# Layer norm statistics in two parts at the entries of softmax attention and of the second memory stage

**Profiler page.** One profiled execution on the slowest core, in us unless ns is written; L12 is line 12 of the kernel. 1 busy time (PEld: TensorE's weight loads), 2 busy tenths in 40 slices (PEclk: granted clock), 3 DMA queues, 4 the chain that ended last, 5 costly groups with the idle time before them and its releaser, 6 DMA issues.

```text
span 3359.5 us, 76093 instructions
## 1 busy us (share of the span) xinstructions
PE 3169.7 (94%) x25806; PEld 2385.2 (71%) x25806; DVE 2389.4 (71%) x4409; ACT 1646.0 (49%) x3112; POOL 1060.1 (32%) x1149
## 2 busy tenths in 40 slices
PE   7899999999999999999999999999877999999977
PEld 6688888888888888888888888887765222222225
DVE  6766666666666666666666666667778999999956
ACT  3433333333343333333333433334542899999975
POOL 3444323433342343234333423434443000000005
PEclk9999999999999999999999999998987999999989
DMA  3100000000000000000000000011001011111101
GB/s 119 41 18 18 22 27 20 17 31 17 20 17 31 20 17 21 28 20 17 31 17 20 17 31 20 17 64 39 1 1 24 18 27 27 28 27 25 26 1 51
DMA packets 42713, 87.00 MB, mean 26 GB/s; under 512 B 12480, under 2 KB 17280, under 8 KB 38112
## 3 DMA queue, kind: packets, MB, share of 16 engines
q1 hardware_dynamic: 42016, 83.32, 8.0%
q10 hardware_dynamic: 576, 2.10, 0.2%
HBM read 60.99 MB, written 8.39 MB: 21 GB/s over the span
## 4 chain that ended last, share of the span: by engine, by line
PE 81%; DVE 11%; ACT 3%; issue 2%; POOL 2%; DMA 0%; DVEq 0%; ACTq 0%; POOLq 0%
PE psum L757 20%; PE psum L732 17%; PE psum L837 11%; DVE m L2104 7%; PE psum L434 6%; PE psum L2019 5%; PE psum L823 3%; PE psum L864 3%; PE psum L2039 3%; PE psum L818 3%; PE psum L866 3%; PE psum L1974 2%; PE psum L799 2%; ACT pp L2066 1%; PE psum L410 1%
## 5 line engine op out<-in xcount | busy, mean ns | idle before, releaser
L996 ACT ACTIVATE kvt<-psum,w_down 128x512 f32<-128x512 f32 x256 | 175.9, 687 | 930.0 <-PE psum L757 930.0
L2104 DVE TENSOR_REDUCE m<-psum 128x1 f32<-128x1024 f32 x512 | 590.4, 1214 | 42.6 <-PE psum L1974 41.4
L2066 ACT ACTIVATE pp<-psum 128x512 f32<-128x512 f32 x1024 | 556.3, 597 | 43.6 <-PE psum L2039 31.4
L1185 DVE TENSOR_TENSOR x<-psum,x 128x512 f32<-128x512 f32 x512 | 342.2, 689 | 89.2 <-PE psum L837 64.7
L2019 PE MATMUL psum<-pp,vst 128*32 128x256 f32 (+1 forms) x3840 | 321.8, 407 | 13.8 <-ACT xb L2074 12.4
L1262 POOL TENSOR_SCALAR w_raw<-w_raw,w_up 128x512 f32<-128x512 f32 x132 | 225.6, 1724 | 325.5 <-DVE w_up L1066 320.2
L757 PE MATMUL psum<-w_lo,xa_hi 128*128 128x256 f16 x2048 | 311.2, 275 | 0.0
L1323 POOL TENSOR_TENSOR sq<-sq,at 128x512 f32<-128x512 f32 x128 | 171.2, 1338 | 436.1 <-ACT at L1031 427.7
L757 PE MATMUL psum<-w_hi,xa_lo 128*128 128x256 f16 x2048 | 307.7, 273 | 0.0
L757 PE MATMUL psum<-w_hi,xa_hi 128*128 128x256 f16 x2048 | 307.7, 273 | 0.0
L757 PEld LDWEIGHTS psum<-w_lo,xa_hi 128*128 128x128 f16 x2048 | 180.9, 98 | 88.2 <-issue 70.6
(11 more groups left out here) (295 smaller groups left out, 7265.7 us busy)
## 6 DMA issues: line engine op xcount, KB each, us to landing
w_raw<-in_w_heads SPq DMA_DIRECT2D x33, 1024.0 KB, 4.8
ow_raw<-in_ow_heads SPq DMA_DIRECT2D x32, 256.0 KB, 2.6
qst<-qkt_hi SPq DMA_DIRECT2D x256, 32.0 KB, 1.9
x<-in_x SPq DMA_DIRECT2D x4, 1024.0 KB, 14.1
dt_tab<-in_decay SPq DMA_DIRECT2D x32, 128.0 KB, 2.0
x_kept<-x SPq DMA_DIRECT2D x4, 1024.0 KB, 4.5
x_in<-x_kept SPq DMA_DIRECT2D x4, 1024.0 KB, 9.2
qst<-qkt_lo SPq DMA_DIRECT2D x128, 32.0 KB, 2.0
```

Of the source, the lines that this page charges most:

```text
L996: act.activation(kvt[:, r, 2 * half:2 * half + 2, :, :], PKV[half].rearrange("p (c a n) -> p c a n", c=2, a=2), ACT.Silu, scale=w_down[:, ...
L1185: dve.tensor_tensor(x[:, tt, :], OUTP[c % 2][:, :], x[:, tt, :], ALU.add)\
L2066: act.activation(pp[:, 4 * (st % 2) + i, :], ST[(4 * st + i) % 3][:, :], ACT.Exp, scale=1.0 / float(np.sqrt(HD))).then_inc(sem("probs"), 1)
L2104: dve.tensor_reduce(m1[:, col:col + 1], SB[slot_of(d, i)].rearrange("p h n -> p (h n)"), AX, ALU.max).then_inc(sem("max_read"), 1)
```

**Timings so far.**

| | before |
|---|---|
| median of 3 runs | 3360.58 us |
| the profiled execution, its span | 3361.32 us, 3359.5 us |
| TensorE matmul busy | 3169.7 us (94%) |
| VectorE, ScalarE, GpSimd busy | 2389.4 us, 1646.0 us, 1060.1 us |
| mean granted TensorE clock | 0.978 |
| chain that ended last: TensorE, VectorE, ScalarE | 81%, 11%, 3% |

**Reference program.**

```python
x = x + 0.5 * ffn(_layernorm(x))          # ffn_a
x = x + linear_attention(_layernorm(x))   # lin
x = x + 0.5 * ffn(_layernorm(x))          # ffn_b
x = x + 0.5 * memory(_layernorm(x))       # mem_a
x = x + softmax_attention(_layernorm(x))  # att: two sequences of 1024 tokens, 32 heads of 16
x = x + 0.5 * memory(_layernorm(x))       # mem_b

def _layernorm(x, axis=-1, eps=1e-05):
    m = jnp.mean(x, axis=axis, keepdims=True)
    v = jnp.var(x, axis=axis, keepdims=True)
    return (x - m) / jnp.sqrt(v + eps)

def _uncertainty(h, Wu1, bu1, Wu2, bu2):  # gives the gate of memory(h)
    var = jnp.var(h, axis=-1)
    log_var = jnp.log1p(var)
    norm_var = log_var / (jnp.mean(log_var) + 1e-06)   # a mean over all tokens
    learned = (jax.nn.gelu(h @ Wu1.T + bu1) @ Wu2.T + bu2)[..., 0]
    return jnp.clip(norm_var * 0.5 + jax.nn.sigmoid(learned) * 2.5, 0.0, 5.0)
```

**Patch.** The sums and roots of att are split in two parts, tiles 0 to 13 and 14 to 15; those of mem_b in tiles 0 to 7 and 8 to 15. The first parts stand inside the stage before, the second parts behind the first tiles' own work. In mem_b the mean of log_var moves from pair 0 to pair 1. TensorE's wait for the end of the stage before is placed later at att, and is replaced by four narrower waits at mem_b. Two memsets move from VectorE to GpSimd.

```diff
--- before.py
+++ after.py
@@ -306,7 +306,7 @@
         for what in ("ve", "sd", "norm"):
             RAISED[what] = {p: 1 for p in PHASES}
         for what in ("ve", "sd", "norm"):
-            RAISED[what].update(ffn_a=3, lin=2, ffn_b=3, mem_a=2)
+            RAISED[what].update(ffn_a=3, lin=2, ffn_b=3, mem_a=2, att=2, mem_b=2)
         RAISED["used"] = {"ffn_a": NT // 2, "ffn_b": NT // 2, "mem_a": NT // 2, "att": NT, "mem_b": NT // 2}
         for what in ("a", "lg", "ex", "ht", "hw", "hwt"):
             RAISED[what] = {p: NT // 2 for p in ("ffn_a", "ffn_b")}
@@ -449,9 +449,11 @@
                     at(q)
                 pair(q, q % 2)
 
-        def mem_pairs(pair, at=None):
+        def mem_pairs(pair, at=None, between=None):
 
             pairs(pair, at)
+            if between:
+                between()
             pair(NP + 1, (NP + 1) % 2)
 
         def tiles(eng, chain, steps, tile):
@@ -1485,7 +1487,7 @@
                         for i in (0, 1):
                             mm = pe.transpose(MEM_A[1 - r][:, i, 384:512], pr[:, 1 - r, i, :], ident[:, :])
                         mm.then_inc(sem("pt"), 1)
-                if type(q) is int and q == 0:
+                if q == (0 if phase == "mem_a" else 1):
                     pe.wait_ge(sem("ls"), past(phase, "ls") + 1)
                     pe.matmul(MEM_Y[0][:, 0:2], ones[:, :], lsum[:, 0:2], start=True, stop=True).then_inc(sem("lm"), 1)
                 if exists(q - 1, NP):
@@ -1525,8 +1527,10 @@
                         hi_act(act, phase, 2 * (q + 1) + s, s, None if fixed_below(q, 1) else q, XTB[s], XT_HI[1 - r])
                 if q < 1 and exists(q + 2, NP):
                     norms_act(act, q + 2)
-                if type(q) is int and q == 0:
+                if q == (0 if phase == "mem_a" else 1):
                     logs()
+                if phase == "mem_b" and q == 2:
+                    act.wait_ge(sem("norm"), past(phase, "norm") + 2)
                 if exists(q - 1, NP):
                     act.wait_ge(sem("cubic"), past(phase, "cubic") + q)
                     act.activation(gt[:, 1 - r, :, :], gc[:, 1 - r, :, :], ACT.Tanh, scale=GELU_SCALE)\
@@ -1548,6 +1552,8 @@
                     act.activation(th1[:, 1 - r, :], lrn[:, 1 - r, :], ACT.Tanh, scale=0.5).then_inc(sem("t1"), 1)
                 if exists(q, NP):
                     read(q, r)
+                if phase == "mem_b" and q == 0:
+                    stats_act(act, phase, TB, NT, 1)
                 if exists(q - 1, NP):
                     for s in (0, 1):
                         t = 2 * (q - 1) + s
@@ -1567,7 +1573,6 @@
                 first_norms_act(act, phase)
                 pairs(pair, rest)
             else:
-                first_norms_act(act, phase)
                 pairs(pair)
 
         def mem_pool(pool, chain, phase):
@@ -1668,6 +1673,8 @@
                 chain(dve.reciprocal(gm[:, 3, :], psm[:, r, :]))
                 chain(dve.scalar_tensor_tensor(gm[:, 2, :], gm[:, 1, :], 0.5, gm[:, 2, :], ALU.mult, ALU.mult))
                 chain(dve.tensor_tensor(gm[:, 2, :], gm[:, 2, :], gm[:, 3, :], ALU.mult))
+                if phase == "mem_a" and q == NP - 1:
+                    stats_root(dve, chain, "att", 0, FIRST, 0)
                 for s in (0, 1):
                     t = 2 * q + s
                     dve.wait_ge(sem("y"), past(phase, "y") + t + 1)
@@ -1679,27 +1686,41 @@
                         dve.wait_ge(sem("x"), past(phase, "x") + 2 * q + (s + 1))
                         bn_dve(dve, "att", 2 * q + s)
 
+            def second_half():
+
+                with dve.Fori(TB, NT) as t:
+                    bn_dve(dve, phase, t)
+                stats_sums(dve, chain, phase, TB, NT, 1)
+                stats_root(dve, chain, phase, TB, NT, 1)
+                variances()
+
             def pair(q, r):
-                if type(q) is int and q == 1:
+                if phase == "mem_a" and q == 1:
                     gates()
                 if exists(q - 1, NP):
                     route(q - 1, 1 - r)
                 if exists(q + 1, NP):
                     los_dve(dve, phase, q + 1, 1 - r)
-                if type(q) is int and q == 0:
+                if phase == "mem_a" and q == 0:
                     sums()
+                if phase == "mem_b" and q == 0:
+                    second_half()
+                if phase == "mem_b" and q == 1:
+                    sums()
+                    gates()
                 if exists(q - 1, NP):
                     learned(q - 1, 1 - r)
                 if exists(q - 2, NP):
                     add(q - 2, r)
             if phase == "mem_a":
                 stats_sums(dve, chain, phase, FIRST, NT, 1)
-                mem_pairs(pair, rest)
+                mem_pairs(pair, rest, lambda: stats_sums(dve, chain, "att", 0, FIRST, 0))
             else:
-                variances()
                 mem_pairs(pair)
             dve.wait_ge(sem("x"), past(phase, "x") + NT)
             dve.sem_inc(phase_done[phase], 1)
+            if phase == "mem_a":
+                stats_sums(dve, chain, "att", FIRST, NT, 1)
 
 
 
@@ -1713,9 +1734,12 @@
 
         def qkv_pe(pe):
             phase = "att"
+            pe.wait_ge(sem("xlo"), past("att", "xlo"))
+            transpose_pe(pe, phase, 0, 0, True, PRJ_XT[0])
+            pe.wait_ge(sem("read"), past("att", "read"))
+            enter(pe, "att")
             pe.wait_ge(sem("att_top"), 1)
             pe.matmul(bank[7][:, 0:2], ones[:, :], w_top[:, :], start=True, stop=True).then_inc(sem("att_bound"), 1)
-            transpose_pe(pe, phase, 0, 0, True, PRJ_XT[0])
             pe.wait_ge(sem("att_lo"), KC)
 
             def turn(t, s):
@@ -1744,7 +1768,10 @@
 
         def qkv_act(act):
             first_norms_act(act, "att")
+            act.wait_ge(sem("used"), past("att", "used"))
             hi_act(act, "att", 0, 0, None, PRJ_XT[0])
+            stats_act(act, "att", FIRST, NT, 1)
+            enter(act, "att")
             act.wait_ge(sem("att_sum"), 1)
             act.activation(s_sum[:, :], s_sum[:, :], ACT.Sqrt).then_inc(sem("att_root"), 1)
             act.wait_ge(sem("att_sum"), 2)
@@ -1802,6 +1829,10 @@
             dve.sem_inc(sem("att_top"), 1)
 
         def qkv_pool(pool):
+            pool.memset(kst[2 * HD:4 * HD, :, :], S_ONE).then_inc(sem("att_ones"), 1)
+            pool.memset(kst[HALF + 2 * HD:HALF + 4 * HD, :, :], S_ONE).then_inc(sem("att_ones"), 1)
+            pool.wait_ge(sem("att_ones"), 2)
+
             def tile(t, s, first, last, pos):
                 pool.wait_ge(sem("att_biased"), t + 1)
                 if not first:
@@ -1826,9 +1857,8 @@
 
         def qkv_dve(dve, chain):
             dve.wait_ge(sem("att_loaded"), 32)
-            dve.memset(kst[2 * HD:4 * HD, :, :], S_ONE).then_inc(sem("att_ones"), 1)
-            dve.memset(kst[HALF + 2 * HD:HALF + 4 * HD, :, :], S_ONE).then_inc(sem("att_ones"), 1)
             lo_dve(dve, "att", 0, 0, PRJ_XT[0])
+            stats_root(dve, chain, "att", FIRST, NT, 1)
 
             dve.wait_ge(sem("att_bound"), 1)
             dve.tensor_scalar(s_sum[:, :], bank[7][:, 0:2], W_LEAST, None, ALU.max).then_inc(sem("att_sum"), 1)
@@ -2065,6 +2095,10 @@
                             act.wait_ge(sem("pv_step"), g - 1)
                         act.activation(pp[:, 4 * (st % 2) + i, :], ST[(4 * st + i) % 3][:, :], ACT.Exp,
                                        scale=1.0 / float(np.sqrt(HD))).then_inc(sem("probs"), 1)
+                if kv == KV - 1 and st == SPAN:
+                    stats_act(act, "mem_b", 0, TB, 0)
+                if kv == KV - 1 and st == SPAN + 1:
+                    first_norms_act(act, "mem_b")
                 d = at_step(st, 8, TB)
                 if d is not None and exists(4 * kv + d, UNITS):
 
@@ -2125,11 +2159,12 @@
                     dve.wait_ge(sem("out_added"), UNITS - 2)
                     with dve.Fori(0, TB) as t:
                         bn_dve(dve, "mem_b", t)
+                    stats_sums(dve, chain, "mem_b", 0, TB, 0)
+                if kv == KV - 1 and st == SPAN:
+                    stats_root(dve, chain, "mem_b", 0, TB, 0)
 
             walk(chain, dve, 4, step)
             dve.wait_ge(sem("out_added"), UNITS)
-            with dve.Fori(TB, NT) as t:
-                bn_dve(dve, "mem_b", t)
             dve.sem_inc(phase_done["att"], 1)
 
         def att_pool(pool, chain):
@@ -2277,12 +2312,9 @@
             enter(act, "ffn_b")
             ffn_act(act, "ffn_b", lambda q: ffn_b_act(act, q), lambda: mem_fused_act(act))
             mem_act(act, "mem_a")
-            enter(act, "att")
-            stats_act(act, "att")
+            stats_act(act, "att", 0, FIRST, 0)
             qkv_act(act)
             att_act(act)
-            enter(act, "mem_b")
-            stats_act(act, "mem_b")
             mem_act(act, "mem_b")
 
         @block.gpsimd
@@ -2332,11 +2364,9 @@
```

(8 more changed lines are left out.)

**After the run.** Change in run time: -0.16%.

The change takes 3355.37 us (median of 20 runs, 3353.12 to 3357.14), the kernel before beside it 3360.55 us (20 runs, 3358.56 to 3361.62): 5.2 us less. The ratio is 0.9984 with a 95% interval of 0.9978 to 0.9990, which is 3.4 to 7.4 us.

What follows compares the result with a forecast made beforehand. Both entries were taken as chains of dependent work in which TensorE waits, so links removed end the kernel earlier. Gains of 4.6 and about 4.4 us sum to 9.0, from 3360.6 to 3351.6 us, range 3346.5 to 3356.5.

Steps and rivals of the forecast that it cites:

- The first entry gains 4.6 us: Between mem_a's last x write and the projections' first product: 10.5 us, less 2.6 of write delay and 3.3 remaining, gains 4.6.
- go to an idle GpSimd: At the entry of att, 3.5 us of memsets, about 1.8 of them ahead of the low part, move to an idle GpSimd.
- The projections and the attention between the entries are left as they are: Between the two entries, the projections and attention were taken as unchanged, with no gain or loss counted.
- The second entry: the routing 7.3 us earlier, less 3 us for the gate mean: At mem_b's start: first routing at about 3272.3 instead of 3279.55, next GpSimd cubic held back some 3 us; gain about 4.4.
- The later pairs keep the gain: In mem_b, the later pairs repeat at 8.8 us each and keep the second entry's gain of about 4.4 us.
- The outcome that the prediction feared most: Waits in the last attention steps and later gate mean stall TensorE and each following pair 1.5 us, ending about 3364 us.

**Why the prediction was right about the direction, and too high in the size.**

The prediction said 3351.6 us, 9.0 us less, in a range from 3346.5 to 3356.5; measured were 3355.37 us, 5.2 us less. That is 0.16%, so of its chances the 0.24 for a change within 0.2% came in and not the 0.73 for a larger gain. The main cause of the gain is the one it gave: at both entries TensorE waits for a chain of statistics, sums, square root and norms, and the change takes links off both. From the first of the last four x writes of the first memory stage to the first projection product the trace has 11.2 us instead of 15.9, and from the last attention copy to the second memory stage's second cubic (GpSimd's first operation for its second pair of tiles) 31.6 instead of 35.6. At the first entry the first tile's high part is ready 4.7 us sooner, which is the whole of it. With the first entry's change alone the kernel took 3356.76 us, with the second's alone 3356.29, against 3359.88 before; each gain's interval reaches from 0 to 6.0 us, and it is the traces (5.1 and 3.8 us less) that tell them apart.

Point by point:

- *The first entry gains 4.6 us.* It gained 4.7 us at the first product, with two errors inside that cancel. The last x writes were delayed by 1.9 us and not 2.6, since ScalarE loaded its table (at 2467.55) while VectorE still made the sums. What follows them took 3.9 us and not 3.3: the memsets "go to an idle GpSimd" was counted as free, and it wasn't. A memset of 1.80 us there held a TENSOR_SCALAR on VectorE, 0.17 us of work, for 1.60 us, and the low part behind it. With the memsets started only after VectorE's root of tiles 14 and 15 the first product came 0.8 us sooner; the low part itself is not held, since one that began under a memset there took its usual 0.69 us. Under "GPSIMD Engine Reference", section 1 (Specifications), the Trainium skill says that GpSimd's access to SBUF is shared with VectorE and contends with instructions in a 2-port performance mode or with two SBUF inputs. The held TENSOR_SCALARs agree with the sharing; the small TENSOR_TENSORs of two SBUF inputs (0.16 us each) that ran under the first memset do not show the second half of it. Whether the TENSOR_SCALARs ran in a 2-port mode no trace tells.
- *The projections and the attention between the entries are left as they are.* This step failed: it set to zero a term that measured 1.3 us in the trace. The first tile's product ran at half clock for longer (6.8 us instead of 6.2 to the second tile), which takes 0.6 us back. The attention took 677.4 us instead of 676.7. Of these 0.7 us, 0.3 are lost in the second of the attention's 32 units, where the full clock comes back (its maxima end 41.7 us after the first one's start, before 41.4); with the first entry alone changed they are lost there too. Another 0.2 us are the second entry's table load on ScalarE (3248.70 to 3249.98), directly ahead of the last attention copy: the copy starts 0.3 us after the end of the product that it reads, and before 0.1 us. The rest is open. The term can also be a gain: with the memsets started later the second tile came 5.7 us after the first product (before 6.2) and the attention took 675.7 us (before 676.7). So 0.8 us at the first product became 4.1 us up to the last x write in the trace, and the median was 3352.09 us, 7.8 us below before. The Trainium skill, "TensorE: Matmul & The Clock Gate", Part 1 (What's actually happening), says that the array's clock is set by how busy TensorE has been recently. That fits this pair of traces: it came to full speed 3.5 us sooner, counted from the first of the last four x writes, where the wait ahead of the product was 1.25 us and not 2.07. It doesn't settle the moment of the return, which came 4.2 us after the first product before the change, with a wait of 2.40 us, and 5.6 us after it in the change.
- *The second entry: the routing 7.3 us earlier, less 3 us for the gate mean (the mean of log_var), which TensorE now forms behind its second product.* The difference is 4.3 us; the prediction wrote 4.4. Counted from the last attention copy, the routing was 7.7 us earlier, and 3.9 us were left at the second cubic, so the gate mean and what goes with it took 3.8 us. With the gate mean's matmul put ahead of the routing's transposes, and VectorE's signal for it ahead of the low parts, that stage was 3.3 us shorter than in the change and the kernel took 3351.39 us. The mechanism held; its size was 0.8 us too small.
- *The later pairs keep the gain.* They did: from the second cubic to the last x write 63.2 us, before 63.1. The outcome that the prediction feared most, a stall of 1.5 us in each pair, did not occur.

The terms at the entries came to 8.6 us for the 9.0 forecast, the stages together to 7.2 us after the 1.3 us between the entries and 0.2 us in the later pairs. The spans differ by 6.2 us, as the trace of the change is 0.9 us behind before it reaches the changed code, and the medians by 5.2 us, twice. The remaining 2 us between the traces' 7.2 and the medians' 5.2 I can't settle: both medians' intervals are wide (3.4 to 7.4 us and 2.4 to 8.4 us), and the traces are one execution each. All seven comparisons use the one trace of before, whose execution was 0.8 us slower than its kernel's median, and all seven give more than the medians do, by 0.2 to 3.5 us. So a stage's size is better taken from differences between traces than as a share of the median's gain.

With the memsets later and the gate mean's matmul sooner together the kernel took 3347.35 us, 12.8 us below before (3360.13). So the change could have brought what was forecast and more; the time of two memsets on a neighbouring engine and the place of one matmul of two columns kept over half of it. Part of that was luck: in its trace 1.6 us of the gain come with a full clock that returned sooner than even before the change, which no edit was made for.

**What to carry to other kernels.**

When work is moved to an idle engine, look at what runs beside it in the new place: a memset of 1.8 us on GpSimd held an operation of 0.17 us on VectorE until it ended, on the critical chain. An estimate that takes busy times ahead of a start must also read the clock at which the next stage begins: a first product 0.8 us sooner went with 4.1 us at the end by the traces, 2.6 us by the medians, since the full clock came back sooner too, and it could as well have come back later. And where a chain is shortened, list what was moved behind it; a result that is ready at 3269.9 us and is fetched by a matmul queued until 3277.4 us is the next wait.

**What was not expected of the hardware.**

- VectorE's TENSOR_SCALAR over f32 in SBUF waits out a memset on GpSimd: 1.60 us in the change and 1.42 us with the memsets late, against 0.17 us, each ending within 0.02 us of the memset's end. TENSOR_TENSOR and SCALAR_TENSOR_TENSOR over 2 numbers a partition ran under the same memsets in 0.16 us, and with the memsets late a low part (a TENSOR_TENSOR with one input in PSUM) began under one and took its usual 0.69 us.
- The moment at which the full clock returns differs between kernels whose first product comes less than 1 us apart, and repeats for each. The second tile came 6.84, 6.92, 6.87 and 6.89 us after the first product in the four kernels with the memsets early, 5.65 and 5.71 us in the two with them late.
- The same instructions behind the attention took 35.55 us before and 34.19 us with the first entry alone changed. Their rows show only the clock to differ: of the first products of mem_b, the second group of four takes 1.48 us before and 0.91 us there.

The two rows, from TensorE's timeline of before and then of the first entry alone:

```profile
3273.18 1.48 PE L434 MATMUL psum<-w_lo,xt_hi 128*128 128x384 f32 x4
```

```profile
3270.33 0.91 PE L434 MATMUL psum<-w_lo,xt_hi 128*128 128x384 f32 x4
```

Both kernels had transposed in the same way before, with 12.84 us of idle time ahead; what decides between the two is left open.
